# Feed-forward products of an adaLN block by one level of Strassen's scheme, and the gate's activation in one Silu

**Profile.** One profiled execution on the slowest core, in us unless ns is written; L12 is line 12 of the kernel. 1 busy time (PEld: TensorE's weight loads), 2 busy tenths in 40 slices (PEclk: granted clock), 3 DMA queues, 4 the chain that ended last, 5 costly groups with the idle time before them and its releaser, 6 DMA issues.

```text
span 2870.4 us, 33447 instructions
## 1 busy us (share of the span) xinstructions
PE 2768.0 (96%) x12896; PEld 1272.0 (44%) x12896; DVE 1326.0 (46%) x1951; ACT 709.7 (25%) x1013; POOL 430.1 (15%) x300
## 2 busy tenths in 40 slices
PE   5999999999799999999999999999999999999999
PEld 2444444444344444444444444444444444444444
DVE  7876667678553333333333333333333333333332
ACT  3235444343332121211112121111212111121211
POOL 0113333367540000000000000000000000000000
PEclk9999999999899999999999999999999999999999
DMA  6232324232560000000000000000000000000000
GB/s 251 103 120 89 134 89 147 90 120 86 178 235 1 30 1 30 7 23 30 1 30 1 30 0 30 30 1 30 1 30 1 30 16 15 30 1 30 0 16 15
DMA packets 73972, 150.75 MB, mean 53 GB/s; under 512 B 19288, under 2 KB 35928, under 8 KB 66272
## 3 DMA queue, kind: packets, MB, share of 16 engines
q1 hardware_dynamic: 73504, 148.02, 14.7%
q0 software_dynamic: 320, 0.53, 0.1%
HBM read 102.38 MB, written 46.16 MB: 52 GB/s over the span
## 4 chain that ended last, share of the span: by engine, by line
PE 77%; DVE 3%; issue 2%; POOL 2%; ACT 1%; DMA 1%; POOLq 0%; DVEq 0%; ACTq 0%
PE bank L1149 17%; PE bank L1151 17%; PE bank L1150 17%; PE bank L1306 8%; PE bank L1304 8%; PE bank L1305 8%; PE bank L1157 1%; POOL arena L529 1%; PE bank L1267 1%; PE bank L1268 1%; PE bank L1269 1%; POOL arena L572 1%; DVE arena L809 1%; PE bank L1193 1%; DVE arena L1018 1%
## 5 line engine op out<-in xcount | busy, mean ns | idle before, releaser
L1149 PE MATMUL bank<-arena 128*128 128x512 f16 x2816 | 1070.4, 380 | 49.4 <-ACT arena L611 23.3
L1151 PE MATMUL bank<-arena 128*128 128x512 f16 x2816 | 1069.8, 380 | 6.1 <-issue 6.1
L1150 PE MATMUL bank<-arena 128*128 128x512 f16 x2816 | 1070.3, 380 | 0.0
L1106 DVE SCALAR_TENSOR_TENSOR arena<-bank,arena 128x512 f32<-128x512 f32 x256 | 192.2, 751 | 713.6 <-ACT arena L758 713.6
L1149 PEld LDWEIGHTS bank<-arena 128*128 128x128 f16 x2816 | 276.2, 98 | 396.1 <-ACT arena L611 28.7
L1151 PEld LDWEIGHTS bank<-arena 128*128 128x128 f16 x2816 | 276.2, 98 | 334.1 <-issue 3.2
L1150 PEld LDWEIGHTS bank<-arena 128*128 128x128 f16 x2816 | 276.1, 98 | 325.9 <-issue 3.7
L758 ACT ACTIVATE arena<-bank,arena 128x512 f32<-128x512 f32 x256 | 175.9, 687 | 880.8 <-PE bank L1151 880.8
L611 ACT ACTIVATE arena<-arena 128x512 f16<-128x512 f32 (+2 forms) x280 | 208.0, 743 | 731.4 <-DVE arena L1111 723.6
L1304 PE MATMUL bank<-arena 128*128 128x512 f16 x1024 | 388.1, 379 | 0.0
L1305 PE MATMUL bank<-arena 128*128 128x512 f16 x1024 | 388.1, 379 | 0.0
(11 more groups left out here) (115 smaller groups left out, 1714.0 us busy)
## 6 DMA issues: line engine op xcount, KB each, us to landing
arena<-x SPq DMA_DIRECT2D x32, 1024.0 KB, 5.6
arena<-x_scratch SPq DMA_DIRECT2D x17, 1024.0 KB, 4.8
arena<-w SPq DMA_DIRECT2D x16, 1024.0 KB, 9.8
x_scratch<-arena SPq DMA_DIRECT2D x16, 1024.0 KB, 3.9
out<-arena SPq DMA_DIRECT2D x15, 1024.0 KB, 4.3
w_scratch<-arena SPq DMA_DIRECT2D x24, 512.0 KB, 7.8
arena<-w2t SPq DMA_DIRECT2D x8, 1024.0 KB, 5.8
arena<-w_scratch SPq DMA_DIRECT2D x4, 2048.0 KB, 15.9
```

Of the source, the lines that this page charges most:

```text
L1106: nc.vector.scalar_tensor_tensor(out=buf, in0=ps[bank_ffn(k)][:, :], scalar=un_gate, in1=buf, op0=ALU.mult, op1=ALU.mult).then_inc(gated, 1)
L1149: nc.tensor.matmul(psum, a_hi, b_hi, start=(i == 0), stop=False)
L1150: nc.tensor.matmul(psum, a_hi, b_lo, start=False, stop=False)
L1151: last = nc.tensor.matmul(psum, a_lo, b_hi, start=False, stop=(i == len(pairs) - 1))
```

**Old kernel.**

| what | value |
|---|---|
| time, median of 3 runs | 2874.36 us (2872.39 to 2875.0) |
| the profiled execution: its time | 2872.24 us |
| the profiled execution: its span | 2870.4 us |
| TensorE busy (matmul) | 2768.0 us (96%) |
| TensorE weight loads | 1272.0 us (44%) |
| VectorE busy | 1326.0 us (46%) |
| ScalarE busy | 709.7 us (25%) |
| GpSimd busy | 430.1 us (15%) |
| mean granted TensorE clock | 0.99 |
| TensorE's share of the chain that ended last | 77% |
| moved by DMA | 150.75 MB, mean 53 GB/s |

**Reference program.**

```python
mod = (_silu(L0_c) @ L0_wmod).reshape(L0_c.shape[0], 6, 1, -1)
...
h = _layernorm(x, axis=-1) * (1 + ca) + sa
x = x + ga * _L0_attn_ref(h, ...)          # products with Wr, Wk, Wv, a scan over time, a norm over all, Wo
h = _layernorm(x, axis=-1) * (1 + cb) + sb
x = x + gb * _L0_ffn_ref(h, L0_ffn_W1, L0_ffn_W2, L0_ffn_W3)

def _L0_ffn_ref(x, W1, W2, W3):
    up_gate = jnp.einsum('bsd,hd->bsh', x, W1)
    up_lin = jnp.einsum('bsd,hd->bsh', x, W3)
    hidden = jax.nn.silu(up_gate) * up_lin
    hidden = fwht(hidden)                      # Walsh-Hadamard transform over the 2048 hidden channels
    out = jnp.einsum('bsh,dh->bsd', hidden, W2)
    return out
```

**Change tried.** Both products of the feed-forward block are made by one level of Strassen's scheme in the Winograd form: each operand is cut into 2x2 blocks, sums and differences of blocks are formed, and seven block products take the place of eight.

- For the hidden products the rows of the weight blocks are W1 and W3 (so the gate and the up product are the two block rows of one result), the inner dimension is the two halves of the 512 channels, and the block columns are two token tiles of 512. There are now 8 super-tiles of two token tiles, and 16 chunks m of 128 hidden channels in each. A chunk has seven products of 6 matrix multiplications of 128x512.
- For the product with W2 the inner dimension is two chunks of hidden channels, the block rows are the two token tiles and the block columns are halves of 64 output channels in each 128. One product with W2 (`down`) follows every 8 chunks; it has seven products of 48 matrix multiplications of 128x256. There are 16 of them.
- The chain of partial sums grows in one bank of PSUM. ScalarE copies the bank to SBUF at three points of it, VectorE adds another bank to two or three such copies, and TensorE goes on adding into the same bank after each copy.
- GpSimd forms the four sums of the normalised tokens (`combine_h`) and of the hidden chunks (`hidden_sums`); ScalarE and VectorE write the float16 halves of seven operands where there were four blocks. In phase 1 GpSimd also forms the four sums of each weight (`combine_w13`, `combine_w2`, each four operations of 128x512 as in `combine_h`), and their high and low halves are seven blocks where there were four.
- The weights are no longer resident: w13 comes in 128 loads of 896 KB (128 x 7168 B) through three buffers, w2 in 112 loads of 512 KB through four buffers.
- The gate's activation is one Silu on ScalarE, and the product of the gate with its sigmoid on VectorE is gone.
- The second layer norm of the first two token tiles and its transposes move into the last stage of phase 1; the later ones sit in the chunks and in `down`. The output of two tiles is stored at the end of a super-tile.

The core of the diff (preparation of the weights, loads, stores, and guards at the edges of the loops are left out):

```diff
...
+            def combine_h(st, kk):
+                done = 2 * st + kk
+                b11, b21, b22, t1, t2, t3, t4 = (h_sum[:, i] for i in range(7))
+                pool.wait_ge(h2_read, KC * (done + 1))
+                nc.gpsimd.tensor_tensor(t1, t3, b11, ALU.subtract).then_inc(h2_sum, 1)
+                pool.wait_ge(h2_sum, 4 * done + 1)
+                nc.gpsimd.tensor_tensor(t3, b22, t3, ALU.subtract).then_inc(h2_sum, 1)
+                nc.gpsimd.tensor_tensor(t2, b22, t1, ALU.subtract).then_inc(h2_sum, 1)
+                pool.wait_ge(h2_sum, 4 * done + 3)
+                nc.gpsimd.tensor_tensor(t4, b21, t2, ALU.subtract).then_inc(h2_sum, 1)
...
+            def hidden_sums(hb, it):
+                q, odd = divmod(it - 2, 2)
+                pair = PAIRS * hb + q
+                m = HALF * hb + 2 * q
+                x, y = up0[m % 4], up1[m % 4]
+                s1, s2, s3, s4 = (hid_sum[:, i] for i in range(4))
+                if not odd:
+                    pool.wait_ge(hid0_done, m + 1)
+                    pool.wait_ge(hid1_done, m + 1)
...
+                    nc.gpsimd.tensor_tensor(s3, x, y, ALU.subtract).then_inc(s_done, 1)
+                else:
+                    pool.wait_ge(hid1_done, m + 2)
+                    nc.gpsimd.tensor_tensor(s1, y, up1[(m + 1) % 4], ALU.add).then_inc(s_done, 1)
+                    pool.wait_ge(s_done, 4 * pair + 2)
+                    nc.gpsimd.tensor_tensor(s2, s1, x, ALU.subtract).then_inc(s_done, 1)
+                    pool.wait_ge(s_done, 4 * pair + 3)
+                    nc.gpsimd.tensor_tensor(s4, up0[(m + 1) % 4], s2, ALU.subtract).then_inc(s_done, 1)
...
+            def hidden_step(hb, it):
+                m = HALF * hb + it
+                before = PAIRS * hb + it // 2 - 2
+                if it < HALF:
+                    act.wait_ge(p1_ready, m + 1)
...
+                    copy(up0[m % 4], bank_chain(m)[:, :]).then_inc(p1_copied, 1)
+                if it > 0 and it <= HALF:
+                    act.wait_ge(c22_done, m)
...
+                    nc.scalar.activation(act1[(m - 1) % 2], gate1, ACT.Silu, scale=un_gate).then_inc(sig1_done, 1)
+                if it >= 2:
+                    high_hidden(hb, it)
+                if it > 0 and it <= HALF:
+                    act.wait_ge(p4_ready, m)
...
+                    nc.scalar.activation(act0, bank_chain(m - 1)[:, :], ACT.Silu, scale=un_gate
+                                         ).then_inc(sig0_done, 1)
+                if it < HALF:
+                    act.wait_ge(p6_ready, m + 1)
...
+                    copy(up1[m % 4], bank_chain(m)[:, :]).then_inc(u2_copied, 1)
...
+                if hb % 2 == 1 and hb < 2 * NS - 1 and it >= 1 and it <= KC:
+                    modulate2(hb // 2 + 1, 0, it - 1, 5 + (it - 1) % 2)
+                if it < HALF:
+                    act.wait_ge(p7_ready, m + 1)
...
+                    copy(gate1, bank_chain(m)[:, :]).then_inc(u3_copied, 1)
...
-                    dve.wait_ge(sig_done, g + 1)
-                    nc.vector.scalar_tensor_tensor(out=buf, in0=ps[bank_ffn(k)][:, :], scalar=un_gate, in1=buf,
-                                                   op0=ALU.mult, op1=ALU.mult).then_inc(gated, 1)
-                    dve.wait_ge(up_ready, g + 1)
-                    dve.wait_ge(gated, g + HC + 1)
-                    nc.vector.scalar_tensor_tensor(out=buf, in0=ps[bank_ffn(k) + 1][:, :], scalar=un_up, in1=buf,
-                                                   op0=ALU.mult, op1=ALU.mult).then_inc(hid_done, 1)
-                    if k == 4 and more:
...
+            def hidden_step(hb, it):
+                m = HALF * hb + it
+                x, y, a1 = up0[(m - 1) % 4], up1[(m - 1) % 4], act1[(m - 1) % 2]
+                if it > 0 and it <= HALF:
+                    dve.wait_ge(u3_copied, m)
+                    nc.vector.tensor_tensor(gate1, gate1, bank_d(m - 1)[:, :], ALU.add).then_inc(c22_done, 1)
+                if it < HALF:
+                    dve.wait_ge(p1_copied, m + 1)
+                    dve.wait_ge(p2_ready, m + 1)
+                    nc.vector.tensor_tensor(up0[m % 4], up0[m % 4], bank_a[:, :], ALU.add).then_inc(c11_done, 1)
+                if it >= 2:
+                    low_hidden(hb, it)
+                if it > 0 and it <= HALF:
+                    dve.wait_ge(c11_done, m)
+                    dve.wait_ge(sig0_done, m)
+                    nc.vector.scalar_tensor_tensor(out=x, in0=x, scalar=un_up, in1=act0, op0=ALU.mult, op1=ALU.mult
+                                                   ).then_inc(hid0_done, 1)
+                    dve.wait_ge(u2_copied, m)
+                    dve.wait_ge(p3_ready, m)
+                    nc.vector.tensor_tensor(y, y, bank_d(m - 1)[:, :], ALU.add).then_inc(c12_done, 1)
+                    dve.wait_ge(sig1_done, m)
+                    dve.wait_ge(c12_done, m)
+                    nc.vector.scalar_tensor_tensor(out=y, in0=y, scalar=un_up, in1=a1, op0=ALU.mult, op1=ALU.mult
+                                                   ).then_inc(hid1_done, 1)
...
-                        hi, lo = hid16[:, k % 2, P * c:P * (c + 1)], hid16[:, k % 2, T + P * c:T + P * (c + 1)]
-                        w_hi, w_lo = w2_sb[:, k, 0:D], w2_sb[:, k, D:2 * D]
-                        nc.tensor.matmul(ps[c][:, :], hi, w_hi, start=(k == 0), stop=False)
-                        nc.tensor.matmul(ps[c][:, :], hi, w_lo, start=False, stop=False)
-                        last = nc.tensor.matmul(ps[c][:, :], lo, w_hi, start=False, stop=(k == HC - 1))
...
-                    for matrix, ready in ((0, gate_ready), (1, up_ready)):
-                        product(ps[bank + matrix][:, :],
-                                [(w13_chunk(matrix, c, 0, k), w13_chunk(matrix, c, 1, k), h[:, c, 0:T],
-                                  h[:, c, T:2 * T]) for c in range(KC)]).then_inc(ready, 1)
-                    if before is not None:
-                        down(before)
-                    before = k
...
+            def hidden_product(psum, m, w, h, first, last):
+                buf = w13_buf[m % 3]
+                for kk in range(2):
+                    nc.tensor.matmul(psum[:, :], buf[:, kk, 2 * w, :], hop[:, h, 2 * kk, :], start=(first and kk == 0),
+                                     stop=False, skip_group_check=True)
+                    nc.tensor.matmul(psum[:, :], buf[:, kk, 2 * w, :], hop[:, h, 2 * kk + 1, :], start=False, stop=False,
+                                     skip_group_check=True)
+                    end = nc.tensor.matmul(psum[:, :], buf[:, kk, 2 * w + 1, :], hop[:, h, 2 * kk, :], start=False,
+                                           stop=(last and kk == 1), skip_group_check=True)
+                return end
+            def fourth(m):
+                pe.wait_ge(u3_copied, m + 1)
+                hidden_product(bank_chain(m), m, A22, T4, False, True).then_inc(p4_ready, 1)
+            def third(m):
+                pe.wait_ge(c22_done, m + 1)
+                hidden_product(bank_d(m), m, S4, B22, False, True).then_inc(p3_ready, 1)
+            def hidden_step(hb, it):
+                m = HALF * hb + it
+                pe.wait_ge(w13_in[m % 3], 16 * (m // 3 + 1))
+                if it == 0:
+                    pe.wait_ge(h2_done, 4 * (hb // 2) + 3)
...
+                hidden_product(bank_chain(m), m, A11, B11, True, False).then_inc(p1_ready, 1)
...
+                hidden_product(bank_a, m, A12, B21, True, True).then_inc(p2_ready, 1)
+                if it > 0:
+                    fourth(m - 1)
+                if hb % 2 == 1 and hb < 2 * NS - 1 and it >= 1 and it <= KC:
+                    st, j = hb // 2 + 1, it - 1
+                    pe.wait_ge(ln2_done, TC * (2 * st + 2))
+                    if j < 2:
+                        pe.wait_ge(gated, 8 * (hb - 1) + 5 + j)
                     else:
-                        pe.wait_ge(hid_done, s * HC + HC + SLOTS[j - 4] + 1)
-                    if isinstance(k, str):
-                        if more:
-                            if k == "t0":
-                                pe.wait_ge(ln2_done, TC * (s + 2))
-                            for pair, c in enumerate((0, 1) if k == "t0" else (2, 3)):
-                                transposes(bank + pair, xh, c).then_inc(t2_ready, 1)
-                        continue
-                    if k == 0:
-                        pe.wait_ge(h2_done, KC * (s + 1))
-                    if k % (HC // KC) == 0:
-                        pe.wait_ge(w13_in[k // (HC // KC)], 16)
-                    for matrix, ready in ((0, gate_ready), (1, up_ready)):
-                        product(ps[bank + matrix][:, :],
-                                [(w13_chunk(matrix, c, 0, k), w13_chunk(matrix, c, 1, k), h[:, c, 0:T],
-                                  h[:, c, T:2 * T]) for c in range(KC)]).then_inc(ready, 1)
-                    if before is not None:
-                        down(before)
```

(147 more changed lines are left out.)

673 lines of the change are left out of this document (430 added, 243 removed).

**Outcome.** Faster: a run takes 3.3% less time than it did.

The changed kernel takes 2780.43 us (median of 4 runs, 2774.92 to 2785.17) against 2873.88 us for the kernel before. The ratio is 0.9674, with a 95% interval from 0.9655 to 0.9694: 93 us, or 3.3%, faster.

A forecast was written before the change was run, and what follows sets the result against it. TensorE was taken to bound phase 2: saving 240 us gave a floor near 2634 us; adding 48 and 42 us of waits and 15 us in phase 1, with 15 us of old gaps partly gone, gave 2725 us, range 2655 to 2810.

The forecast's parts named there:

- What bounds the kernel, and what the change saves: Phase 2: TensorE is the bound; fewer hidden multiplications save 165 us and shorter ones with W2 75 us, together 240 us.
- That the other engines have slack within a chunk: Phase 2 chunks: TensorE needs 9.0 us, ScalarE about 5.6, VectorE about 6.3, GpSimd two sums of 1.27 us.
- 2.6 us of cover: Phase 2 chunks: each in-place chain leaves a copy only two products of TensorE's time, 2.6 us, to finish.
- the 16 products with W2: Phase 2: each waits 3 us for the last pair's sums through GpSimd, ScalarE and VectorE, about 48 us.
- seven boundaries: Phase 2, between super-tiles: new operands cost 6 us at each, 42 us in all.
- the small gaps of phase 2 before: Phase 2 of the kernel before: 15 us of small gaps, said to be partly gone after the change.
- mostly in gaps: Phase 1 tiles preparing weights: about 8 us more GpSimd work each, costing 15 us with the later stores at the end.
- The way to a slower kernel: Phase 2 chunks: ordered waits stretch 9.0 us to 10.8, adding 230 us, ending near 2950 us; chance of slower 0.06.

**Why the prediction was right in direction and 55 us too low.**

The forecast was 2725 us, within 2655 to 2810; 2780.43 us was measured, where the kernel before takes 2873.88 us. In short: one level of Strassen's scheme took about 242 us of matrix multiplication from the engine that bounds the kernel, and this is the cause of the faster time. Of it 75 us were given back in phase 2, at the boundaries of the super-tiles above all, and 80 us in phase 1, where preparing the weights for seven products made TensorE wait. The second was forecast as 15 us, and that is where the forecast failed.

**What bounds the kernel, and what the change saves.** The step was that TensorE bounds phase 2 and that 768 matrix multiplications of 512 columns fewer, and 5376 of 256 columns in place of 3072 of 512, save 240 us at pitches of 0.215 and 0.109 us. This held. The pitches after are 0.216 and 0.109 us, which makes the saving about 242 us; 5376 of each with 224 transposes give a floor of 1161 + 586 + 24 = 1771 us. With the operands of the next super-tile left out, phase 2 took 1798 us, which is this floor with 6 us of waits for loads, 11 us after the last multiplication and 9 us more, mostly stretches at half clock (512 columns 0.43 us apart, as from 914.5 to 918.2 us, right after a wait of 10.2 us that ends phase 1). With an eighth product put back in both places the kernel took 3002.5 us, 222 us more than with seven and 131 us more than the kernel before: without the saving the new arrangement would be a loss.

**That the other engines have slack within a chunk.** The forecast counted 5.6 us of ScalarE and 6.3 us of VectorE in a chunk of 9.0 us, and 2.6 us of cover for each copy of a bank into which TensorE goes on adding. It held: the trace shows no wait in the 128 chunks except for loads (10.7 us). The Silu in place of the Sigmoid and a multiplication is off the path for the same reason: alone in the kernel before it took 189 us from VectorE and left the time at 2872.5 us, ratio 0.9999.

**What phase 2 gives back.** The forecast was 48 us for the 16 products with W2 and 42 us for seven boundaries, less the small gaps of phase 2 before: these were 15 us, called "partly gone", but the total of 2725 us comes out only if 14 of them are taken off. That makes 76 us given back, and 75 us was measured (phase 2 went from 2038 to 1871 us, 167 us of the 242). The agreement is luck, for the shares were wrong. Products with W2 away from a boundary wait for nothing, where 3 us each were forecast. Each boundary costs 7.4 us of waiting, 52 us in all where 42 were forecast, and then TensorE starts again at 1.2 GHz. The trace of ScalarE there, in the kernel after:

```profile
1109.40 1.06 ACT L752 ACTIVATE arena<-arena 128x1024 f16<-128x1024 f32 x1 [2.77 <-POOL arena L723]
1110.74 4.23 ACT L752 ACTIVATE arena<-arena 128x1024 f16<-128x1024 f32 x3 [0.29 <-POOL arena L725]
1117.39 1.45 ACT L773 ACTIVATE arena<-bank,arena 128x512 f32<-128x512 f32 x2 [2.42 <-DVE arena L1238]
```

and of TensorE:

```profile
1110.53 0.27 PE L1686 MATMUL bank<-arena 128*128 128x256 f16 x1
1118.23 1.12 PE L1461 MATMUL bank<-arena 128*128 128x128 f32 x4 [7.42 <-ACT arena L773]
```

ScalarE waits for GpSimd's sums of the last hidden chunk, then copies these and the first set of new operands, then waits for VectorE to finish the low halves, and only then reads the transposes' bank (L773). TensorE waits from 1110.8 to 1118.2 us. With the work on the new operands at these boundaries left out (ScalarE's copies and second set of modulations, VectorE's low halves, GpSimd's second four sums) the kernel took 2711.6 us, 69 us less; 52 us of this are the waits, and phase 2's granted clock went from 0.98 to 1.00. With the waiting transposes left out instead it took 2790.4 us, 10 us more than the changed kernel: TensorE then stopped at the next of ScalarE's copies, in the same queue.

**What phase 1 gives back.** The forecast saw 8 us more of GpSimd's work in each tile where weights are prepared and put it "mostly in gaps", 15 us in all with the later stores. This is the step that failed: phase 1 grew by 80 us, from 832 to 912.6 us. The amount of work was about right, the place was wrong. In each of the eight tiles that prepare W1 and W3 the time between two tiles rose by some 5 us. A chain of waits, in one of them in the kernel after, GpSimd first:

```profile
348.33 4.96 POOL L689 TENSOR_TENSOR arena<-arena 128x512 f32<-128x512 f32 x4 [2.20 <-DVE arena L1331]
353.24 3.10 POOL L602 TENSOR_TENSOR arena<-arena 128x1536 f16<-128x1536 f32 x1
356.30 4.59 POOL L605 TENSOR_TENSOR arena<-arena 128x2048 f16<-128x2048 f32 x1
```

VectorE:

```profile
350.93 0.75 DVE L1331 SCALAR_TENSOR_TENSOR arena<-bank,arena 128x512 f32<-128x512 f32 x1 [0.48 <-POOL arena L689]
...
356.28 5.15 DVE L1043 TENSOR_TENSOR arena<-arena 128x512 f16<-128x512 f32 x2
```

ScalarE and TensorE:

```profile
357.78 0.80 ACT L847 ACTIVATE arena<-arena 128x512 f16<-128x512 f32 x1
361.54 0.81 ACT L840 ACTIVATE arena<-arena 128x512 f32<-128x512 f32 x1 [2.96 <-DVE arena L1043]
...
362.96 0.67 ACT L752 ACTIVATE arena<-bank,arena 128x512 f32<-128x512 f32 x1
```

```profile
359.31 0.38 PE L1455 MATMUL bank<-arena 128*128 128x512 f16 x1
363.68 0.61 PE L1453 MATMUL bank<-arena 128*128 128x512 f16 x1 [4.00 <-ACT arena L752]
```

GpSimd makes the low halves of seven blocks in 3.10 + 4.59 us where four blocks took 4.06 us. VectorE's two float16 subtractions (L1043, each 0.68 us when undisturbed) take 5.15 us: the second begins at 356.88 us and lasts until 361.43 us, just past the end of GpSimd's long one at 360.89 us. ScalarE waits for it, its copy out of PSUM (L752) comes late, TensorE waits 4.0 us, and the next matrix multiplications start 0.43 us apart instead of 0.216. The same holds in six of the eight tiles: one L1043 takes 4.55 to 4.63 us, until GpSimd's long subtraction is over. In the kernel before GpSimd's one subtraction of 4.06 us met a small operation of VectorE in the same tile, with less harm:

```profile
341.22 4.06 POOL L578 TENSOR_TENSOR arena<-arena 128x2048 f16<-128x2048 f32 x1
```

```profile
342.59 2.72 DVE L794 TENSOR_SCALAR arena<-arena 128x4 f32<-128x4 f32 x1
```

VectorE's operation ends at 345.31 us, GpSimd's at 345.28, and the float16 subtractions come after both. The longest of these took 2.58 us between 232 and 600 us before the change, and 4.63 us in the same tiles after it.

With the low halves of the four sums left out the kernel took 2740.5 us, 40 us less than with all of it, and phase 2 began 37 us earlier: the tiles that prepare W1 and W3 were as fast as before the change, and none of VectorE's float16 subtractions there took over 2.6 us. With the sums themselves left out instead, and their low halves still made, it took 2768.2 us, 12 us less, 6 of them in phase 1. So 37 of the 80 us are shown by experiment to come from one operation of 4 to 4.6 us in eight tiles; that it acts by holding up VectorE is read from the traces.

The other 40 us are read from the trace alone. They lie in the tiles that prepare W2 and in the last stage: TensorE's waits there rose from 28 to 60 us, and the granted clock is 0.90 where it was 0.93. The wait for GpSimd ahead of the Walsh-Hadamard product rose from 10.1 to 21.6 us, and phase 2's first products wait 10.2 us for the low halves of the operands (L1238). Which piece of work here is to blame was not tried.

**The way to a slower kernel**, that copies and sums make a chunk 10.8 us long, did not come: the chunks run at TensorE's pace.

**What to carry to other kernels.**

Here the saving on the bounding engine could be summed by pitches, also with halved columns, because the trace had one stream of about that length; with one product in eight added again the time rose by 222 us where the pitches give 250, as some waits shrank. What is given back has to be looked for at the seams (stage ends, super-tile boundaries) and in side work that other stages take on: ask of each added operation of an idle engine which operation of another engine stands behind it, and for how long, not whether there is idle time for it. And where TensorE waited for ScalarE's queue, leaving out the waiting instruction moved the wait; leaving out the work ahead in that queue removed it.

**What the runs showed of the hardware.**

- In six of eight tiles a subtraction on VectorE with both inputs in SBUF, beside a long subtraction on GpSimd, did not end before that one: 4.55 to 4.63 us instead of 0.68 us. In one of these tiles a VectorE operation with one input in PSUM (L1331) took its usual 0.75 us from 350.93 us on, in the middle of GpSimd's additions. By the Trainium skill, page "SBUF — State Buffer", section "Who interferes with whom", a VectorE instruction with two SBUF inputs contends with a GpSimd one that reads SBUF, and one with at most one SBUF input outside the two-port modes does not; the trace agrees with both.
- Each of TensorE's waits of 3.9 to 7.4 us was followed by a stretch of TensorE at a granted clock of 0.50 to 0.55 (pitch 0.43 us for 512 columns, 0.213 us for 256). Phase 2 stood at 0.98 with seven such waits and at 1.00 without them.
- 128 loads of 896 KB with 4.6 us each from issue to landing, through three buffers beside chunks of 9 us, made TensorE wait for 10.7 us in all.
